# Adder tiles of the pixels inside the image, eight quads a channel, and y summed by TensorE

### What does this kernel compute?

```python
def adder_conv(x, w):
    patches = lax.conv_general_dilated_patches(x, filter_shape=(3, 3), window_strides=(1, 1), padding=[(1, 1), (1, 1)])
    p, wf = patches.reshape(N, Cin * 9, H * W), w.reshape(Cout, Cin * 9)
    def per_channel(wc):
        return -jnp.sum(jnp.abs(p - wc[None, :, None]), axis=1)
    return lax.map(per_channel, wf).transpose(1, 0, 2).reshape(N, Cout, H, W)

residual = x
out = adder_conv(shift_conv(x, w_shift1), w_add1)
out = jax.nn.relu(batchnorm(out, bn1_gamma, bn1_beta))
out = adder_conv(shift_conv(out, w_shift2), w_add2)
x = jax.nn.relu(batchnorm(out, bn2_gamma, bn2_beta) + residual)
```

### Which lines change?

The tiles hold only the pixels whose tap falls inside the image: 27 of 28 columns for a tap to the side, 108 of 112 rows for a tap up or down, both for a corner. y and the input lose the padding of their rows. A step makes four output channels of each group, eight quads each; in each channel every group has one tile in which VectorE adds a corner tap to a side's (m in the plan), while VectorE makes 13 tiles of one tap (v) and ScalarE 15 (a) in all four. What the pixels outside give, |w| or the like, comes from constant planes of edge pixels, and the sum of y from a row of TensorE sums that nine small transfers put into nine shifted rows; one matmul a bank opens the sums with all of them. The convolution is made in seven pieces of a full bank, ScalarE copies them to y, and ScalarE also applies the batch norm to the input. Results go to the input's buffer, and the next input is loaded after their store.

```diff
-JS = 2
+JS = 4
...
-ACT_TAPS = 4
 ACT_SLOTS, DVE_SLOTS = 5, 6
-TILES = (
-    "021000110101300",
-    "003011020010110",
-    "210100102000021",
-    "000212001021001",
-)
+NW, N, NE, WEST, MID, EAST, SW, S, SE = range(TAPS)
+MERGED = ((N, NW), (WEST, SW), (EAST, NE), (S, SE))
+CHANNEL = (
+    ((N, N, N, N), "mvaa"),
+    ((MID, MID, MID, MID), "avav"),
+    ((WEST, WEST, WEST, WEST), "amva"),
+    ((SW, SE, SW, SW), "vaav"),
+    ((EAST, EAST, EAST, EAST), "vama"),
+    ((SE, NE, SE, NE), "vava"),
+    ((S, S, S, S), "aavm"),
+    ((NE, NW, NW, NW), "avvv"),
 )
...
+BY_MAX = tuple(tuple(sorted([taps[g] for taps, makers in CHANNEL if makers[g] != "a"] + [MERGED[g][1]]))
+               for g in range(GROUPS))
...
+def rows_within(tap):
+    dy = tap // 3 - 1
+    return (IMGS if dy < 0 else 0), (ROWS - IMGS if dy > 0 else ROWS)
+def cols_within(tap):
+    dx = tap % 3 - 1
+    return (1 if dx < 0 else 0), (W - 1 if dx > 0 else W)
...
-        y = [sb(f"y{i}", [C, HP * IMGS, WP]) for i in range(2)]
-        xin = sb("xin", [C, HP * IMGS, WP])
-        box = sb("box", [C, PIX])
+        y = [sb(f"y{i}", [C, ROWS, W]) for i in range(2)]
+        xin = sb("xin", [C, HP * IMGS, W])
...
+        def tile_of(ring, slot, tap):
+            (r0, r1), (c0, c1) = rows_within(tap), cols_within(tap)
+            return ring[:, slot, 0:(r1 - r0) * (c1 - c0)].rearrange("p (r w) -> p r w", w=c1 - c0)
+        def within(tile, base, tap):
+            (b0, _), (d0, _) = rows_within(base), cols_within(base)
+            (r0, r1), (c0, c1) = rows_within(tap), cols_within(tap)
+            return tile[:, r0 - b0:r1 - b0, c0 - d0:c1 - d0]
...
+        def bank_out(g, tap, b):
+            (r0, r1), (c0, c1) = bank_rows(tap, b), cols_within(tap)
+            return rows_of(dist[PER_GROUP * g:PER_GROUP * (g + 1), b, :])[:, r0 - b * BANK_ROWS:r1 - b * BANK_ROWS, c0:c1]
+        def bank_in(tile, tap, b):
+            (r0, r1), (first, _) = bank_rows(tap, b), rows_within(tap)
+            return tile[:, r0 - first:r1 - first, :]
...
+            def spread_sums(c):
+                sp.wait_ge(sum_kept, BANKS * (c + 1))
+                for tap in range(TAPS):
+                    (r0, r1), (c0, c1) = rows_within(tap), cols_within(tap)
+                    sp.dma_start(plane(TAPS + tap)[:, r0:r1, c0:c1], window(plane(SUM_ROW), tap)).then_inc(planes_in, 16)
...
+            def chunk_io(c, parity, more):
+                if more or parity == 0:
+                    spread_sums(c + 1)
                 sp.wait_ge(act_kept, (c + 2) * N_ACT_BANKS)
                 sp.sem_inc(passed, 1)
                 sp.wait_ge(dve_kept, (c + 2) * N_DVE_BANKS)
...
+                store(sp, out_now, c, stored)
+                if more:
+                    sp.wait_ge(stored, 16 * store.dmas * (c + 2))
+                    sp.sem_inc(passed, 1)
+                    sp.wait_ge(counted, BANKS * (c + 2))
+                    load_chunk(sp, out_rows, c + 2, input_in)
...
-                pool.wait_ge(piece_kept, BANKS + c * STEPS)
-                pool.wait_ge(stored, 16 * store.dmas * (c + 1))
-                pool.wait_ge(counted, BANKS * (c + 1))
-                src = window(y[parity], ACT_TAPS)
-                for n in range(BOX_STEPS):
-                    if n:
-                        pool.wait_ge(boxed, c * BOX_STEPS + n)
-                        src = rows_of(box[:, :])
-                    pool.tensor_tensor(rows_of(box[:, :]), src, window(y[parity], ACT_TAPS + 1 + n), ALU.add)\
-                        .then_inc(boxed, 1)
...
+            def body(c, parity, jj, results_out=None):
                 u = c * STEPS + jj
...
+                bases = 0
+                for q in range(QUADS):
+                    merged = None
+                    mine = [t for t in range(DVE_TILES) if DVE_PLAN[t][0] == q]
+                    for t in sorted(mine, key=lambda t: DVE_PLAN[t][4] is None):
+                        _, p, g, tap, corner = DVE_PLAN[t]
+                        if t == DVE_AHEAD and results_out:
+                            results_out()
+                        if t == first_of(DVE_PLAN, p):
+                            dve.wait_ge(staged, u * (3 * JS) + 3 * (p + 1))
+                        tile = tile_of(dve_ring, DVE_SLOT[t], tap)
+                        w = w_now[:, p, g, tap:tap + 1]
+                        dve.wait_ge(quads_done, u * QUADS + QUADS + freed_by(DVE_BEFORE[t], DVE_PLAN))
+                        made = dve.tensor_scalar(tile, window(y[parity], tap), w, None, ALU.max)
+                        if corner is None:
+                            made.then_inc(dve_tiles, 1)
+                        else:
+                            made.then_inc(dve_base, 1)
+                            bases += 1
+                            merged = within(tile, tap, corner), p, g, corner
+                    if merged:
+                        part, p, g, corner = merged
+                        dve.wait_ge(dve_base, u * DVE_BASES + bases)
+                        dve.scalar_tensor_tensor(part, window(y[parity], corner), w_now[:, p, g, corner:corner + 1], part,
+                                                 ALU.max, ALU.add).then_inc(dve_tiles, 1)
             def results(c):
+                dve.wait_ge(quads_done, (c + 1) * STEPS * QUADS + QUADS)
+                dve.wait_ge(stored, 16 * store.dmas * (c + 1))
                 for b in range(1, BANKS, 2):
...
+                    dve.tensor_copy(out_now[:, b * BANK_PIX:(b + 1) * BANK_PIX], dist[:, b, :]).then_inc(dve_kept, 1)
...
+            def normalise(c):
...
+                scale, shift = norm
+                act.wait_ge(input_in, 16 * LOADS * (c + 1))
+                act.activation(out_now, out_now, ACT.Relu, bias=shift, scale=scale).then_inc(normed, 1)
+            def keep_piece(c, parity, jj):
+                act.wait_ge(piece_done, (c + 1) * BANKS + jj)
+                act.activation(y[1 - parity][:, bass.ds((jj - 1) * BANK_ROWS, BANK_ROWS), :], rows_of(piece_ps), ACT.Copy)\
+                    .then_inc(piece_kept, 1)
+            def keep_sum(c, jj):
+                act.wait_ge(sum_done, (c + 1) * BANKS + jj)
+                act.activation(planes[SUM_ROW:SUM_ROW + 1, bass.ds((jj - 1) * BANK_PIX, BANK_PIX)], sum_ps[0:1, :], ACT.Copy)\
+                    .then_inc(sum_kept, 1)
+            def body(c, parity, more, jj, results_out=None):
                 u = c * STEPS + jj
-                for t, (q, p, g, (tap,)) in enumerate(ACT_PLAN):
+                for t, (q, p, g, tap, _) in enumerate(ACT_PLAN):
+                    if t == PIECE_AT and more:
+                        keep_piece(c, parity, jj)
+                    if t == SUM_AT and more:
+                        keep_sum(c, jj)
...
-                    act.activation(rows_of(act_ring[:, ACT_SLOT[t], :]), window(y[parity], tap), ACT.Abs,
+                    act.activation(tile_of(act_ring, ACT_SLOT[t], tap), window(y[parity], tap), ACT.Abs,
...
             def results(c):
+                act.wait_ge(quads_done, (c + 1) * STEPS * QUADS + QUADS)
+                act.wait_ge(stored, 16 * store.dmas * (c + 1))
+                act.wait_ge(counted, BANKS * (c + 1))
                 for b in range(0, BANKS, 2):
...
+                    act.activation(out_now[:, b * BANK_PIX:(b + 1) * BANK_PIX], dist[:, b, :], ACT.Copy).then_inc(act_kept, 1)
...
+            def piece(ps, row0):
+                for tap in (MID,) + tuple(t for t in range(TAPS) if t != MID):
+                    last = pe.matmul(piece_out(ps, tap), wq[:, tap, :], piece_in(tap, row0), start=(tap == MID), stop=(tap == SE),
+                                     skip_group_check=True)
                 last.then_inc(piece_done, 1)
...
             def next_piece(c, jj):
                 input_ready(c + 1)
-                pe.wait_ge(piece_kept, BANKS + c * STEPS + jj)
-                piece(piece_ps, jj * PIECE_ROWS, PIECE_ROWS)
-            def quads(c, jj):
+                pe.wait_ge(sum_kept, BANKS * (c + 1) + jj - 1)
+                piece(piece_ps, (jj - 1) * BANK_ROWS)
+            def next_sum(c, parity, jj):
+                pe.wait_ge(piece_kept, BANKS * (c + 1) + jj)
+                pe.matmul(rows_of(sum_ps), ones[:, :], y[1 - parity][:, bass.ds((jj - 1) * BANK_ROWS, BANK_ROWS), :],
+                          start=True, stop=True).then_inc(sum_done, 1)
+            def quads(c, parity, more, jj):
...
+                    if q == SUM_QUAD and more:
+                        next_sum(c, parity, jj)
                     pe.wait_ge(act_tiles, u * ACT_TILES + sum(t[0] <= q for t in ACT_PLAN))
                     pe.wait_ge(dve_tiles, u * DVE_TILES + sum(t[0] <= q for t in DVE_PLAN))
                     for b in range(BANKS):
...
+                        for g, (t, maker, p, tap) in enumerate(quad):
+                            tile = tile_of(act_ring, ACT_SLOT[t], tap) if maker == "a" else tile_of(dve_ring, DVE_SLOT[t], tap)
```

(191 more changed lines are left out.)

115 lines of the change are left out of this document (41 added, 74 removed).

### What does the profiler show before the change?

How to read it: one execution, slowest core, us unless ns; L and a number is a source line. 1 busy time by engine, 2 the same in 40 slices (tenths; PEclk the granted TensorE clock), 3 DMA queues, 4 the chain that set the end, 5 groups by cost and what they waited for, 6 DMA issues and landing times. The chain is left out here.

```text
span 26065.0 us, 513350 instructions
## 1 busy us (share of the span) xinstructions
PE 23375.4 (90%) x227104; PEld 8589.6 (33%) x227104; DVE 24995.4 (96%) x14480; ACT 23743.9 (91%) x9699; POOL 3398.7 (13%) x1783
## 2 busy tenths in 40 slices
PE   8989899898989999897998989899898989989798
PEld 3333333333333333222333333333333333322366
DVE  8999999999999999998999999999999999999766
ACT  8999999999999999997999999999999999999633
POOL 1111111111111111111111111111111111111100
PEclk9999999999999999999999999999999999999999
DMA  0000000000000000000000000000000000000000
GB/s 8 2 6 0 5 2 3 4 0 6 2 6 0 2 3 0 3 2 10 2 2 6 2 6 2 6 2 2 6 2 6 2 6 2 2 3 0 13 26 24
DMA packets 256436, 120.22 MB, mean 5 GB/s; under 512 B 233352, under 2 KB 240816, under 8 KB 253744
## 3 DMA queue, kind: packets, MB, share of 16 engines
q1 hardware_dynamic: 254768, 93.11, 2.6%
HBM read 54.56 MB, written 38.54 MB: 4 GB/s over the span
## 5 line engine op out<-in xcount | busy, mean ns | idle before, releaser
L416 ACT ACTIVATE l_act_ring<-l_y,l_w_now 128x3136 f32<-128x3136 f32 x8192 | 23152.1, 2912 | 1275.9 <-PE l_psum L486 1098.8
L486 PE MATMUL l_psum<-l_dve_ring,l_pick 128*32 128x448 f32 x100352 | 21015.3, 544 | 1109.6 <-ACT l_act_ring L416 764.8
L486 PE MATMUL l_psum<-l_act_ring,l_pick 128*32 128x448 f32 x114688 | 21024.8, 546 | 931.1 <-DVE l_dve_ring L360 467.3
L355 DVE TENSOR_SCALAR l_dve_ring<-l_y,l_w_now 128x3136 f32<-128x3136 f32 x7168 | 13092.2, 1876 | 279.3 <-PE l_psum L486 269.1
L360 DVE SCALAR_TENSOR_TENSOR l_dve_ring<-l_y,l_w_now,l_dve_ring 128x3136 f32<-128x3136 f32 x3072 | 10924.8, 3556 | 108.8
L486 PEld LDWEIGHTS l_psum<-l_act_ring,l_pick 128*32 128x32 f32 x114688 | 6300.1, 111 | 8386.8 <-issue 6649.8
L486 PEld LDWEIGHTS l_psum<-l_dve_ring,l_pick 128*32 128x32 f32 x100352 | 6194.5, 110 | 7751.5 <-issue 6711.0
L282 POOL COPY l_w_now<-l_wadd 128x36 f32 (+1 forms) x512 | 903.2, 1764 | 20973.4 <-PE l_psum L486 20973.1
L285 POOL COPY l_pick<-l_strip 128x32 f32 (+1 forms) x1024 | 1746.6, 1734 | 0.0
L456 PE MATMUL l_psum<-l_xin,l_wq 128*128 (+2 forms) x4284 | 878.8, 362 | 379.5 <-issue 243.2
L456 PEld LDWEIGHTS l_psum<-l_xin,l_wq 128*128 128x128 f32 x4284 | 762.1, 200 | 600.0 <-issue 553.2
(11 more groups left out here) (133 smaller groups left out, 3095.2 us busy)
## 6 DMA issues: line engine op xcount, KB each, us to landing
l_xin<-x SPq DMA_DIRECT2D x32, 392.0 KB, 7.8
kept<-l_box SPq DMA_DIRECT2D x8, 1568.0 KB, 5.1
l_xin<-kept SPq DMA_DIRECT2D x8, 1568.0 KB, 14.5
kept<-l_box SPq DMA_DIRECT2D x32, 392.0 KB, 17.3
t_conv_in<-kept SPq DMA_DIRECT2D x32, 392.0 KB, 3.3
t_x_in<-x SPq DMA_DIRECT2D x32, 392.0 KB, 3.9
out<-t_out_ch SPq DMA_DIRECT2D x32, 392.0 KB, 2.4
l_act_ring<-w_shift SPq DMA_DIRECT2D x2, 576.0 KB, 3.7
```

The lines of the kernel that those rows point to most:

```text
L355: ins = dve.tensor_scalar(tile, window(y[parity], tap), w_now[:, p, g, tap:tap + 1], None, ALU.max)
L416: act.activation(rows_of(act_ring[:, ACT_SLOT[t], :]), window(y[parity], tap), ACT.Abs, bias=w_now[:, p, g, tap:tap + 1], scale=-1.0).then ...
L486: last = pe.matmul(dist[PER_GROUP * g:PER_GROUP * (g + 1), b, :], pick[:, p, 0 if is_act else 1, :], tile[:, b * BANK_PIX:(b + 1) * BANK_P ...
```

### What were the times without the change?

| | us |
|---|---|
| median of 3 runs (26097.33 to 26167.82) | 26125.08 |
| span of the profiled execution | 26065.0 |
| TensorE busy | 23375.4 (90%) |
| VectorE busy | 24995.4 (96%) |
| ScalarE busy | 23743.9 (91%) |
| GpSimd busy | 3398.7 (13%) |

### What did the forecast say?

VectorE and ScalarE were taken to bound the kernel together, with TensorE becoming a third bound. 26,125 - 1,460 (channels) - 100 (turns) + 60 (setup) gave about 24,600 us, range 24,200 to 25,200.

### What happened to the run time?

| | before | after |
|---|---|---|
| median, us | 26137.01 (4 runs, 26097.33 to 26167.82) | 24608.93 (4 runs, 24598.63 to 24622.52) |
| span of the profiled execution, us | 26065.0 | 24620.8 |
| TensorE, VectorE, ScalarE busy | 90%, 96%, 91% | 94%, 91%, 87% |

The account below looks back on a forecast made before the run.

Parts of the forecast that it names:

- the start itself: Steps of the kernel before: two output channels of each group took 91.89 us, 45.95 us a channel.
- fewer pixels a tile: Steady steps: priced by pixels kept, a channel costs ScalarE about 41 us, VectorE 42.1, TensorE about 42.
- TensorE becomes a third bound: Steady steps: TensorE, idle a tenth of the time before, joins VectorE and ScalarE as a bound at about 42 us a channel.
- The strongest counter-case: VectorE's plain instructions lose their double rate on rows of 27 pixels: 58 us a channel, about 32,000 us; slower given 0.07.
- First failed step: Turn between chunks: GpSimd's additions were hidden, so removing them gives nothing.
- Second failed step: Steady steps: three engines within 1 us and short rings cost about 1 us of mutual waiting, 43.1 us a channel.
- Third failed step: Turns between chunks: they lose the closing sums but keep the eviction, saving 100 us or so in all 16.
- The setup: Start of each layer: the longer setup takes back some 30 us each, 60 us in the sum.

### Why was the prediction right, and where three of its steps were wrong?

The forecast was 24,600 us and 24,608.93 us were measured. The direction and the mechanism were right; that the number fits to 9 us is luck, since terms were mis-sized by 100 to 430 us each, in opposite ways. One of them is the start itself: the forecast took a step of the kernel before at 91.89 us, and the mean over its steps away from the turns is 92.56 us, some 170 us more in 256 steps.

**The main cause: fewer pixels a tile.** The forecast priced each engine's work by the pixels that are kept. With full tiles put back and all else of the change left in, the kernel took 25,656.78 us, 1,048 us more, and a step of four channels 184.5 us instead of 176.8, as long as two steps before the change (183.8 us). This is two thirds of the 1,528 us. It holds with the new division of the tiles in place, which by itself left the step as long as it was; the crop in the old division was not tried. The prices held: VectorE's channel was put at 42.1 us, and it runs at 41.4 us where nothing holds it; ScalarE was put at 41 and has 162 to 164 us busy for four channels; TensorE was put at 42 with its pieces and shows 170.25 us for four. That TensorE becomes a third bound was right too: it was busy for 168.80 of 184 us before, and for 170.25 of 177 us after.

**The strongest counter-case didn't come.** Rows of 27 pixels could have halved the rate of VectorE's plain instruction, for some 32,000 us. It takes 1,732 ns for 2,916 pixels and 1,846 ns for 3,136, the same rate. The Trainium skill's page "VectorE: DVE Perf Modes", section "Mode 2×_2P — use both read ports for one tensor", says that an instruction with one source can run at two results a cycle, in fp32 too, if source and destination are in SBUF and their outermost dimensions are even (or odd and equal), and that one with two tensor inputs can't. Here the outermost dimension is 108 or 112 rows, and the trace agrees: the adding instruction, with two inputs, takes 3,249 ns for the same 2,916 pixels.

**First failed step: "GpSimd's additions were hidden and give nothing."** They ran beside VectorE, and VectorE's instructions next to them took 33.7 us instead of 10.6. With the additions cut to one row each, the kernel before took 25,735.23 us instead of 26,122.81: 388 us, or 24 us a chunk. The change takes them away altogether, so a quarter of the gain is this. No engine is seen waiting for these additions in the trace; they act through the length of another engine's instructions. The Trainium skill's page "SBUF — State Buffer", section "Who interferes with whom", says that a VectorE instruction in a two-port mode excludes GpSimd, and one with two SBUF inputs a GpSimd instruction that reads SBUF, each time for a whole instruction. By that rule additions and VectorE's instructions take turns, and the trace agrees: four and four in the same 33.7 us.

**Second failed step: "about 1 us of mutual waiting: 43.1 us a channel."** A channel took 44.2 us (176.8 us a step), 1.6 us above the 42.6 us that TensorE was busy (170.25 us of a step). The cause is the ring of buffers for VectorE's tiles, too short at six slots for a kernel whose three engines are within about 4% of each other. With seven slots, and middle tiles 4 rows smaller, the kernel took 23,798.24 us and a step 170.5 us. That is 811 us less than with six, and some 700 of them are the ring's, since by an estimate from the pixels the smaller tiles are worth at most 97 us. A part of it is that 68 tiles a step don't divide by six: the last 20 run on five slots, and in steps without a piece of the next chunk's convolution VectorE waits only there, 4.85 us. But with the same six slots and the short passes spread out, the waits moved and the kernel still took 24,518.39 us, 91 us less, so the share of the short passes isn't settled. The forecast's 1.1 us a channel too little, over the 392 channels in the 98 steps with a piece, is about 430 us; the steps without one took 170.7 us, 42.7 us a channel, 0.4 us less than forecast.

**Third failed step: "the turns: 100 us less."** The eviction of the results and the next input fall between two chunks. By the starts of ScalarE's tiles in the traces, the steps around such a turn took this much more than ordinary ones: with the additions cut out of the kernel before, 9 us in the first layer and 25 us in the second; in the kernel after, 18 and 15 us. That is about 17 us a turn either way, so the turns gave nothing beside the additions. In the first layer the next input is now loaded after the store, and TensorE waited 62.7 us for it in all, at five turns. In the second layer GpSimd no longer applies the batch norm to the input, for which TensorE had waited 122 us in all in the kernel before; ScalarE does it now, and TensorE waits 51.0 us in all for that. Neither was tried by itself.

**The setup.** It was put at 60 us more for both layers; the first quad of the first layer starts about 15 us later than before. The crop and the additions make 1,048 + 388 = 1,436 of 1,528 us if they simply add. Of the 92 us left, some 70 are, by an estimate, the 14 or so steps without a piece in the last chunks: with full tiles they took 179.3 us, and two steps there 184.3 us before the change.

### What carries over to other kernels?

- When a change brings three coupled engines within a few per cent of each other, price the ring as well: look at where an engine waits for a slot, and at how many tiles a loop body has against the slots. One slot more was worth some 700 us here; spreading the short passes only 91 us.
- Work on GpSimd isn't free just because nothing waits for it. Compare the length of VectorE's instructions beside it with their usual length before calling it hidden.
- Cropping the padding out of every tile paid here nearly in proportion to the pixels: ScalarE's mean tile fell from 2,901 ns with full tiles to 2,792 ns, 0.962 of it for 0.957 of the pixels. VectorE's rate didn't mind rows of 27.

### What did the runs show of the hardware?

GpSimd can be shut out far longer than one instruction of VectorE. Its copies of 36 weights took 1.8 us on average before, 13.8 us after, and 29.3 us with seven slots. The median stayed at 1.6 to 1.8 us in all of them; the mean comes from 126 of the 512 copies after the change, about one a step, that lasted over 5 us, the longest 88.6 us. In the kernel after, one copy lasts 47 us and ends in VectorE's first gap, of 0.17 us at 9226.4. GpSimd's timeline, then VectorE's:

```profile
9179.22 47.24 POOL L350 COPY l_w_now<-l_wadd 128x36 f32 x1 [35.50 <-PE l_psum L600]
9226.41 0.36 POOL L353 COPY l_pick<-l_strip 128x32 f32 x2
```

```profile
9221.07 5.32 DVE L405 TENSOR_SCALAR l_dve_ring<-l_y,l_w_now 128x3136 f32<-128x3136 f32 x3
9226.56 1.79 DVE L405 TENSOR_SCALAR l_dve_ring<-l_y,l_w_now 128x3024 f32<-128x3024 f32 x1 [0.17 <-PE l_psum L600]
```

A gap isn't always needed: a copy that started at 9315.12 took 1.68 us though VectorE ran without a gap, and with the short passes spread out no copy took over 2.6 us. What decides is open. The long copies cost the kernel after little, since weights are staged three channels ahead: TensorE waited 3.8 us in all for them, and the kernel without such copies, that with the short passes spread out, was only 91 us faster. With seven slots ScalarE waited 244.9 us in all for copies of GpSimd. VectorE's instructions beside these copies keep their length, unlike beside the large additions.

TensorE's clock fell at turns. At one of them TensorE waited 4.13 us for the eviction, within the matmuls that open the sums; in the 20 us that begin with this wait the granted clock was 0.57 (a mix of 2.4 and 1.2 GHz), and in the 20 us behind them full again. First TensorE's timeline, then the busy times of three stretches at this turn of the kernel after, the clock behind GpSimd's:

```profile
8719.89 9.32 PE L611 MATMUL l_psum<-l_planes,l_planes_w 18*128 18x448 f32 x12 [4.13 <-DVE l_xin L422]
```

```profile
8700.00:8716.00 16.00, 13.06 (x138) 4.69 (x129) 15.54 (x9) 12.67 (x9) 1.86 (x2) 1.00 0.01 2
8716.00:8736.00 20.00, 16.11 (x68) 5.96 (x72) 11.47 (x8) 5.49 (x2) 3.37 (x2) 0.57 0.19 80
8736.00:8756.00 20.00, 20.00 (x228) 6.62 (x224) 17.59 (x10) 19.47 (x8) 0.00 (x0) 1.00 0.01 2
```
